# First attention of a decoder on one core: where row maxima, small biases and shift columns are made, and when the query stack is turned again

## The edit

- The maxima are reduced by VectorE straight into the query stack's maximum column in fp16 (`maximum`); the float32 tile `nm`, the copy, and the remainder of its rounding (`stack_maxima`) are gone; the second maximum column stays zero, and the scores' shift is the rounded maximum.
- The biases of tau and delta come in by a matmul of ones with rows of bf16 parts, in PSUM (`sum_tau_delta`), so that `take_td` is one instruction. The table of bias parts becomes 32 columns wider.
- The two shift columns of the key stack are written by GpSimd (`stack_deltas`) and not by VectorE; `turn_keys` waits for them.
- TensorE turns the query stack again ahead of the projections 5, 6 and 7, where 5 and 6 stood before it; VectorE copies the turned stack (`copy_again`) before it takes the queries (`take_q`).

```diff
--- before.py
+++ after.py
@@ -243,7 +243,7 @@
 
 
 BIAS_AT, BIAS_COLS = columns([
-    ("a_v", D), ("a_out", D), ("a_q", D), ("a_k", D), ("a_td", 2 * H),
+    ("a_v", D), ("a_out", D), ("a_td", 2 * H), ("a_q", D), ("a_k", D),
     ("x_q", D), ("x_kv", 2 * D), ("x_out", D), ("router", E0), ("l_b", D),
     ("l_s", 3), ("log_temp", 1)])
 
@@ -269,8 +269,8 @@
         mid = ctx.enter_context(nc.sbuf_tensor("fold_mid", [P, 2 * KT * TAPS * D], F32))
         lb = ctx.enter_context(nc.sbuf_tensor("fold_lb", [P, 2 * KT * 3 * P], F32))
         cb = ctx.enter_context(nc.sbuf_tensor("fold_cb", [P, 2 * KT * P], F32))
-        thirds = [ctx.enter_context(nc.sbuf_tensor(f"fold_third{k}", [P, 2 * D], BF16)) for k in range(3)]
-        left = ctx.enter_context(nc.sbuf_tensor("fold_left", [P, 2 * D], F32))
+        thirds = [ctx.enter_context(nc.sbuf_tensor(f"fold_third{k}", [P, 2 * D + 2 * H], BF16)) for k in range(3)]
+        left = ctx.enter_context(nc.sbuf_tensor("fold_left", [P, 2 * D + 2 * H], F32))
         banks = mem.banks
         first = WB_AT["x_q"][0]
 
@@ -415,7 +415,7 @@
                 dve.tensor_tensor(mem.w_v[1][:, :], mem.w("a_v"), mem.w_v[0][:, :], ALU.subtract)
 
                 order = Order(dve, sig["dve_step"])
-                both, parts, here = mem.bias[:, 0:2 * D], mem.bias_parts[:, :], mem.const("ident")
+                both, parts, here = mem.bias[:, 0:2 * D + 2 * H], mem.bias_parts[:, :], mem.const("ident")
                 order.step(dve.tensor_copy(thirds[0][:, :], both))
                 order.wait()
                 order.step(dve.tensor_tensor(left[:, :], both, thirds[0][:, :], ALU.subtract))
@@ -587,7 +587,6 @@
 
             u.on = u.kf
             u.td = sb("td", NT * 2 * H)
-            u.nm = sb("nm", NT * H)
             u.q_t, u.k_t = sb("q_t", HP * S, F16), sb("k_t", HP * S, F16)
             u.rec = sb("rec", NT * H)
             u.xp = tiles(mem.x_pad[p][:, :], KT)
@@ -669,11 +668,14 @@
                 def sum_tau_delta(u, i):
 
                     pe.wait_ge(u["td_parts_ready"], i.now)
+                    row = mem.bias_parts[:, 2 * D:2 * D + 2 * H]
+                    pe.matmul(tiles(u.low[:, 0:NT * 2 * H]), mem.ones[:, :],
+                              row.unsqueeze(1).to_broadcast([P, NT, 2 * H]), start=True, stop=False)
                     for t in range(NT):
                         for s in range(2):
                             mm = pe.matmul(u.low[:, (t * 2 + s) * H:(t * 2 + s + 1) * H],
                                            u.td_parts[:, s * S + t * P:s * S + (t + 1) * P], mem.const("quarters"),
-                                           start=True, stop=True)
+                                           start=False, stop=t == NT - 1 and s == 1)
                     mm.then_inc(u["td_made"], 1)
 
                 def turn_queries(u, i, t):
@@ -683,6 +685,7 @@
 
                 def turn_keys(u, i, t):
                     pe.wait_ge(u["k_stack_ready"], i.now)
+                    pe.wait_ge(u["deltas_stacked"], i.now)
                     pe.wait_ge(u[f"q_t_ready{t}"], i.now)
                     transpose_stack(pe, mem, (u.high, u.low)[t], u.k_stack, t).then_inc(u[f"k_t_made{t}"], 1)
 
@@ -708,7 +711,7 @@
 
                 def turn_again(u, i):
 
-                    pe.wait_ge(u["neg_max_ready"], i.now)
+                    pe.wait_ge(u["max_taken"], i.count(8, 8))
                     transpose_stack(pe, mem, u.low, u.q_stack, 1).then_inc(u["q_again_made1"], 1)
                     transpose_stack(pe, mem, u.high, u.q_stack, 0).then_inc(u["q_again_made0"], 1)
 
@@ -821,11 +824,10 @@
                     if w:
                         project_qk(w, j, 4)
                         sum_tau_delta(w, j)
-                        project_qk(w, j, 5)
-                        project_qk(w, j, 6)
                     turn_again(u, i)
                     if w:
-                        project_qk(w, j, 7)
+                        for n in (5, 6, 7):
+                            project_qk(w, j, n)
                     columns_of_scores(u, i, w, j, w_before, 0)
                     if w_before:
                         output(other(u), w_before, 0)
@@ -977,6 +979,18 @@
                     for r in (0, 2 * DH):
                         ins = pool.tensor_copy(u.kst[:, :, r:r + DH], heads(u.kf[:, :]))
                     ins.then_inc(u["k_hi"], 1)
+
+                def stack_deltas(u, i):
+
+                    deltas = u.td_v[:, :, 1, :]
+                    kd = u.k_stack[:, :].rearrange("p (t h c) -> p t h c", t=NT, c=STACK)
+                    pool.wait_ge(u["td_ready"], i.now)
+                    settle(pool, sig)
+                    pool.tensor_copy(kd[:, :, :, C_DELTA], deltas).then_inc(u["delta_hi"], 1)
+                    pool.wait_ge(u["delta_hi"], i.now)
+                    settle(pool, sig)
+                    pool.tensor_tensor(kd[:, :, :, C_DELTA + 1], deltas, kd[:, :, :, C_DELTA], ALU.subtract
+                                       ).then_inc(u["deltas_stacked"], 1)
 
                 order = Order(pool, sig["pool_step"])
 
@@ -1011,12 +1025,14 @@
                         convolve(twins[1], j, part)
                         if part == 0:
                             high_keys(w, j)
+                            stack_deltas(w, j)
                     order.restart()
 
                 def half(u, i, w, j, w_before, v):
                     for part in range(4):
                         if w and part == 2:
                             high_keys(w, j)
+                            stack_deltas(w, j)
                         if v:
                             convolve(u, v, part)
                     order.restart()
@@ -1046,21 +1062,16 @@
 
                 def take_td(u, i):
                     dve.wait_ge(u["td_made"], i.now)
-                    for t in range(NT):
-                        ins = dve.tensor_tensor(tiles(u.td[:, :])[:, t, :], u.low[:, t * 2 * H:(t + 1) * 2 * H],
-                                                mem.row("a_td"), ALU.add)
-                    order.step(ins)
-                    order.wait()
-
-                    dve.tensor_scalar(u.td[:, :], u.td[:, :], -85.0, None, ALU.max).then_inc(u["td_logits"], 1)
+                    dve.tensor_scalar(u.td[:, :], u.low[:, 0:NT * 2 * H], -85.0, None, ALU.max
+                                      ).then_inc(u["td_logits"], 1)
 
                 def scale_queries(u, i):
 
                     dve.wait_ge(u["td_exp"], i.now)
                     order.step(dve.tensor_scalar(u.td[:, :], u.td[:, :], 1.0, None, ALU.add))
                     order.wait()
-                    order.step(dve.reciprocal(u.td[:, :], u.td[:, :]))
-                    order.wait()
+                    dve.reciprocal(u.td[:, :], u.td[:, :]).then_inc(u["td_ready"], 1)
+                    dve.wait_ge(u["td_ready"], i.now)
                     dve.wait_ge(u["q_ready"], i.now)
                     for t in range(NT):
                         ins = dve.scalar_tensor_tensor(
@@ -1072,13 +1083,8 @@
                 def stack_keys(u, i):
 
                     dve.wait_ge(u["k_hi"], i.now)
-                    dve.tensor_tensor(u.kst[:, :, DH:2 * DH], heads(u.kf[:, :]), u.kst[:, :, 0:DH], ALU.subtract)
-                    deltas = u.td_v[:, :, 1, :]
-                    kd = u.k_stack[:, :].rearrange("p (t h c) -> p t h c", t=NT, c=STACK)
-                    order.step(dve.tensor_copy(kd[:, :, :, C_DELTA], deltas))
-                    order.wait()
-                    dve.tensor_tensor(kd[:, :, :, C_DELTA + 1], deltas, kd[:, :, :, C_DELTA],
-                                      ALU.subtract).then_inc(u["k_stack_ready"], 1)
+                    dve.tensor_tensor(u.kst[:, :, DH:2 * DH], heads(u.kf[:, :]), u.kst[:, :, 0:DH], ALU.subtract
+                                      ).then_inc(u["k_stack_ready"], 1)
 
                 def stack_queries(u, i):
 
@@ -1100,16 +1106,9 @@
                     t, cp = divmod(s, 4)
                     dve.wait_ge(u["rows_made"], i.count(8, s + 1))
                     at = t * H + 4 * cp
-                    dve.tensor_reduce(u.nm[:, at:at + 4].rearrange("q (c p) -> q p c", p=2),
+                    dve.tensor_reduce(u.qst[:, at:at + 4, C_MAX].rearrange("q (c p) -> q p c", p=2),
                                       u.rows_pair[s % 2].rearrange("q (p c k) -> q p c k", p=2, c=2), AX.X, ALU.max,
                                       negate=True).then_inc(u["max_taken"], 1)
-
-                def stack_maxima(u, i):
-                    dve.wait_ge(u["max_taken"], i.count(8, 8))
-                    order.step(dve.tensor_copy(u.qst[:, :, C_MAX], u.nm[:, :]))
-                    order.wait()
-                    dve.tensor_tensor(u.qst[:, :, C_MAX + 1], u.nm[:, :], u.qst[:, :, C_MAX],
-                                      ALU.subtract).then_inc(u["neg_max_ready"], 1)
 
                 def copy_again(u, i):
                     dve.wait_ge(u["q_again_made1"], i.now)
```

(10 more changed lines are left out.)

## The computation

```python
q_in = linear(x, Wq_w, Wq_b).transpose(0, 2, 1)
Q3 = conv1d(q_in, convq_w, convq_b, (1, 1))
Q = linear(concat([q_in, Q3], 1).transpose(0, 2, 1), qproj_w, qproj_b)   # K likewise
V = linear(x, Wv_w, Wv_b)
tau   = sigmoid(conv1d(gelu(conv1d(x_conv, tau1_w, tau1_b, groups=D)), tau2_w, tau2_b))
delta = sigmoid(conv1d(gelu(conv1d(x_conv, del1_w, del1_b, groups=D)), del2_w, del2_b))
scores = einsum('bhqd,bhkd->bhqk', Q, K) / sqrt(DK)
scores = scores * tau[..., None] + delta[:, :, None, :]
attn = softmax(scores, axis=-1)
out = linear(einsum('bhqk,bhkd->bhqd', attn, V), out_w, out_b)
```

## Where the time went without the edit

| | |
|---|---|
| time, median of 3 (lowest to highest) | 2374.84 us (2374.06 to 2378.29) |
| profiled execution, span | 2373.4 us |
| PE busy | 2118.5 us (89%) |
| DVE busy | 1581.6 us (67%) |
| ACT busy | 1269.2 us (53%) |
| POOL busy | 1081.7 us (46%) |
| mean granted TensorE clock | 0.955 of full speed |

### One profiled run, no edit

One profiled execution on the slowest core, in us unless ns is written; L12 is line 12 of the kernel. 1 busy time (PEld: TensorE's weight loads), 2 busy tenths in 40 slices (PEclk: granted clock), 3 DMA queues, 4 the chain that ended last, 5 costly groups with the idle time before them and its releaser, 6 DMA issues. The chain is left out here.

```text
span 2373.4 us, 47648 instructions
## 1 busy us (share of the span) xinstructions
PE 2118.5 (89%) x17582; PEld 1476.8 (62%) x17582; DVE 1581.6 (67%) x3079; ACT 1269.2 (53%) x2058; POOL 1081.7 (46%) x1228
## 2 busy tenths in 40 slices
PE   7899999996886599979999979953999999999998
PEld 5566666663664378855666658831676676676675
DVE  5788888885897655547888746676555555555553
ACT  2466666663443366536666645432655655655643
POOL 2878888851220122126666214302455355355352
PEclk9899999998998699999999999976999999999999
DMA  5000000000002233311011000042444344345332
GB/s 229 1 2 1 0 0 0 0 1 6 9 8 71 94 116 120 115 45 37 27 27 27 1 13 21 11 142 78 107 105 103 84 108 106 78 108 110 73 83 27
DMA packets 66920, 136.03 MB, mean 57 GB/s; under 512 B 11200, under 2 KB 52368, under 8 KB 59920
## 3 DMA queue, kind: packets, MB, share of 16 engines
q1 hardware_dynamic: 37264, 87.65, 10.6%
q0 software_dynamic: 29568, 47.21, 10.1%
HBM read 100.22 MB, written 34.60 MB: 57 GB/s over the span
## 5 line engine op out<-in xcount | busy, mean ns | idle before, releaser
L3407 ACT ACTIVATE f_h<-bank,f_b 128x512 f32<-128x512 f32 x256 | 176.2, 688 | 275.1 <-PE bank L176 268.4
L3450 DVE TENSOR_TENSOR f_hidlo<-f_h,f_hidhi 128x512 f16<-128x512 f32 x256 | 177.2, 693 | 164.5 <-ACT f_hidhi L3408 160.4
L176 PE MATMUL ring<-f_w2hi,f_hidhi 128*128 128x256 f16 x1024 | 280.0, 273 | 5.9 <-DVE f_hidlo L3450 3.7
L176 PE MATMUL ring<-f_w2lo,f_hidhi 128*128 128x256 f16 x1024 | 280.0, 273 | 0.0
L176 PE MATMUL ring<-f_w2hi,f_hidlo 128*128 128x256 f16 x1024 | 279.9, 273 | 0.0
L3507 POOL DMA_INDIRECT out<-f_y,f_to_row x128 | 203.3, 1588 | 98.2 <-DVE f_y L3465 52.2
L176 PE MATMUL bank<-f_xthi,f_w1hi 128*128 128x512 f16 x512 | 194.1, 379 | 0.3 <-DVE f_xtlo L3428 0.3
L176 PE MATMUL bank<-f_xtlo,f_w1hi 128*128 128x512 f16 x512 | 194.0, 379 | 0.0
L176 PE MATMUL bank<-f_xthi,f_w1lo 128*128 128x512 f16 x512 | 194.0, 379 | 0.0
L3408 ACT ACTIVATE f_hidhi<-bank,f_b 128x512 f16<-128x512 f32 x256 | 174.4, 681 | 0.0
L3492 POOL DMA_INDIRECT f_xg<-tokens,f_from_row x128 | 148.8, 1163 | 47.9 <-issue 34.6
(11 more groups left out here) (627 smaller groups left out, 6064.2 us busy)
## 6 DMA issues: line engine op xcount, KB each, us to landing
f_raw<-in_e_w SPq DMA_DIRECT2D x32, 1024.0 KB
c_raw<-in_e_w SPq DMA_DIRECT2D x16, 1024.0 KB
slots_out<-c_y SPq DMA_DIRECT2D x40, 128.0 KB, 4.1
x<-in_x SPq DMA_DIRECT2D x1, 4096.0 KB
tokens<-c_xn SPq DMA_DIRECT2D x16, 256.0 KB, 2.4
tokens<-f_xn SPq DMA_DIRECT2D x16, 256.0 KB, 2.7
out<-x SPq DMA_DIRECT2D x1, 4096.0 KB, 15.2
wb<-in_wb SPq DMA_DIRECT2D x1, 3096.0 KB, 31.8
```

The costliest lines, as they stand in the source:

```text
L176: mm = pe.matmul(out, left[a], right[b], start=first and n == 0, stop=last and n == 2)
L3407: act.activation(h32[n % 4][:, :], src, ACT.Gelu_apprx_tanh, bias=bias).then_inc(sig["h_full"], 1)
L3450: dve.tensor_tensor(hid_v[1][:, it, at], h32[n % 4][:, :], hid_v[0][:, it, at], ALU.subtract).then_inc(sig["h_lo"], 1)
```

## Forecast, written ahead of the run

TensorE was taken as the bound of the first attention. Waits of 17.4 us at most, less 1.5 for the bias matmuls, gave 15.9, of which 14.5 was taken: 2360 us, range 2352 to 2369.

## Timing with the edit

About level: a run takes 0.46% less time than it did.

The kernel with the change took 2365.24 us (median of 4 runs, 2364.19 to 2367.79) against 2375.32 us (2374.06 to 2378.29): a ratio of 0.9954, 95% interval 0.9940 to 0.9968, so 10.1 us or 0.46% faster. Its profiled execution took 2366.27 us, with a span of 2364.5 us, 8.9 us shorter than the profiled span before; what follows is read from these two executions.

The account below looks back on a forecast made before the run.

Parts of the forecast that it names:

- TensorE is the bound, and only gaps in its order pay: First attention: TensorE is busy 28.63 of a steady 30.0 us half, so gain comes only from gaps in its order.
- Sum of the waits that close, 17.4 us, less 1.5 for the bias matmul, and 14.5 us taken: TensorE's waits, 7.1, 6.9, 2.3 and 1.1 us, close at most; 1.5 us of added matmuls leave 15.9, shaded to 14.5.
- GpSimd has room, and its convolutions are needed only microseconds after they end: GpSimd, idle some 5.5 of 30 us per half, can take two small operations; its convolutions are needed some microseconds later.
- The wait for the keys closes, 3.1 us of it in the first half: Before the second score columns: VectorE takes the keys at once, so TensorE's wait of 6.9 us in all closes.
- The shift columns' move closes the wait for the turned queries: Two columns, 1.32 and 1.37 us per half, leave VectorE for GpSimd; TensorE's 7.1 us wait for the turned queries closes.
- The turn no longer stands behind the maxima's copy and subtraction: The query stack's second turn is freed of them; TensorE waits 2.3 us for maxima, 1.1 for the stack turned again.
- The counter-case, GpSimd holding up VectorE's operations by 1 us in every half: GpSimd's new operations and displaced convolutions delay VectorE where TensorE needs it: about 2376 us; within 0.2% was given 0.09.

## Looking back

### Why the prediction was right in its direction and too large in its sum

The forecast was 2360 us, 14.8 us faster; measured were 10.1 us. **The main cause of the gain:** in the 14 steady halves (a half is the stretch for one of the 16 entries; the first and the last stand apart) TensorE no longer waits for VectorE's copy of the turned queries (7.1 us before) and for the keys that VectorE takes (3.7 us), and a half is 28.83 us and not 29.87: 14.5 us. **The main cause of the shortfall:** in the first half the change makes GpSimd wait 5.40 us for a value that VectorE makes, with the convolutions behind it; the half takes 36.97 us and not 31.51.

- *TensorE is the bound, and only gaps in its order pay.* Right in the main. In the half shown VectorE lost 4.3 us of work; over the 14 halves TensorE lost 11.6 us of idle time and 2.9 us of busy time. With the maxima, the order and the bias of the change but the shift columns on VectorE, a half was 28.94 us, only 0.11 us more: in the kernel after TensorE is busy for 28.3 of 28.83 us, so little is left to gain from its gaps.
- *Sum of the waits that close, 17.4 us, less 1.5 for the bias matmul, and 14.5 us taken.* The steady halves gave just 14.5 us, and that is luck. Of the 17.4 us only some 10.8 lay in the steady halves, 3.1 were one wait in the first half, and 3.4 lay behind the steady halves, in the last entry's. The 10.8 us closed, but 3.7 us came in their place, for the stack of the next queries. The rest of the 14.5 us is smaller gaps and shorter busy time, which the sum did not have. The last 3.4 us (2.3 for the maxima, 1.1 for the stack turned again) hardly closed: 1.7 and 1.1 us are left, since there no projection of a next entry stands between. The bias matmul was sized right by the run that took it out: 0.09 us per half.
- *GpSimd has room, and its convolutions are needed only microseconds after they end.* This is the step that failed. It was read in a steady half, where it holds: GpSimd writes the columns there without a wait. The waits were read from 99 us on, and the front lies ahead of that. In the front the order is another: one entry's shift columns stand ahead of three quarters of the next entry's convolutions, and the sigmoid they wait for comes late. It is not GpSimd's work (1.26 us for the two operations there) but its waiting. With the two operations moved behind one more part of the convolution and nothing else changed, the kernel took 2357.41 us, 19.6 us faster than the kernel before in the same runs, and the first half 28.56 us.
- *The wait for the keys closes, 3.1 us of it in the first half.* It did, down to 0.6 us, and the kernel after with the shift columns put back on VectorE shows what that is worth: a first half of 26.93 us, 4.6 us less than before, of which 2.4 are idle time of TensorE and 2.2 busy time, at a granted clock of 1.00 and not 0.89. In the change the loss of 10.0 us (36.97 against 26.93) hides this. Part of the loss is the clock: behind the idle 5.70 us TensorE's 16 matmuls of tau and delta took 1.94 us and not 1.07, and the granted clock from 100 to 124 us was 0.79; it was 1.00 with the two operations moved. That part is not the same everywhere: four other kernels in which GpSimd waited 5.4 to 5.7 us had 0.88 to 0.90 in this stretch and first halves of 34.8 to 36.6 us, a fifth 0.79 and 37.6 us.
- *The shift columns' move closes the wait for the turned queries.* Only half right. On the kernel before, this move alone shortened a half by 0.91 us; but put back on VectorE in the kernel after, it lengthened one by only 0.11 us. The parts are substitutes: each brings VectorE in time for TensorE, and the second finds nearly nothing left. The prediction gave each wait to one part and could not see this.
- *The turn no longer stands behind the maxima's copy and subtraction.* Right that the two belong together, but in the kernel before these two instructions cost nothing in the steady halves, since projections 5 and 6 covered them, and no wait for them is listed there. In the kernel after, with both the maxima and the turn as before, a half took 29.02 us, with the turn alone as before 29.03. With the turn ahead and the maxima in two steps it took 30.28 us and the kernel 2382.23 us, slower than before: nine of the 14 halves had a wait of 1.17 to 1.34 us, four of them the slower clock behind it.
- *The counter-case, GpSimd holding up VectorE's operations by 1 us in every half.* It did not come: with the shift columns on GpSimd a half is 28.83 us, with all else equal and the columns on VectorE 28.94. Holds there still are, but short ones in the half shown: an operation of VectorE's on tau and delta took 0.66 us beside one of GpSimd's additions, and 0.20 us in the front while GpSimd stood waiting.

### What to carry to other kernels

Before work goes to an idle engine, ask what the work waits for, and follow the engine's order in every place where it is issued, the front and the tail too, and read the waits in each of them apart; an engine with 5 us to spare has none while it stands at a semaphore with other work behind it. Gains of several parts that feed the same bound don't add: take them one by one, out of the new kernel and into the old. Where TensorE has few gaps, a wait of 1.2 us put into its stream may cost 2.8 us, as in four of nine halves here, by the clock that falls behind it.

### What the runs showed of the hardware

- TensorE's clock fell behind some waits of only 1.2 us in a stream that was otherwise full: with the maxima in two steps and the turn ahead, the projections' starts went from 0.11 to 0.22 us apart in four of the nine halves with such a wait, and were 0.11 us apart again 3.5 to 4.3 us behind its end. These four halves took 31.8 to 32.1 us; the other five took 30.1 to 30.4 us. Gaps of 0.3 to 0.6 us in the kernel before left it at 1.00. What tells the four from the other five stays open. The Trainium skill, page "TensorE: Matmul & The Clock Gate", section "What's actually happening", names the same two rates, 1.2 and 2.4 GHz; the spacings in this trace agree.
- A small VectorE operation on SBUF took 0.2 to 0.3 us or up to 1.38 us, in the same place of the program, by whether GpSimd was then in one of its additions (mostly 1.27 us each, at most 1.8). The clearest pair is one instruction at the same moment of two kernels. In the kernel with the change GpSimd stands waiting at 79.28 us; with its two operations moved behind one more convolution part it is in an addition that began at 79.16 us:
```profile
79.28 0.20 DVE L1071 TENSOR_SCALAR a_td<-a_td 128x64 f32<-128x64 f32 x1 [0.32 <-ACT a_td L902]
79.28 1.19 DVE L1072 TENSOR_SCALAR a_td<-a_td 128x64 f32<-128x64 f32 x1 [0.32 <-ACT a_td L902]
```
  The subtraction for the second shift column is another: 1.37 us in the kernel before, 0.30 us with VectorE's work earlier. The Trainium skill, "GPSIMD Engine Reference", section "Key points", says that the two engines share SBUF interfaces and contend when VectorE works in a 2-port performance mode or has two SBUF inputs. The subtraction has two, and this case's trace agrees. The operation at 79.28 us and the cast of the first shift column (1.32 us) have one and were held too; in which mode they ran, no trace here shows.
- The cast of the queries' high parts, 128x1024 to fp16 from 512 columns read twice, took 1.05 us on ScalarE and 0.68 us on VectorE (medians of 16, in two kernels; the longest on VectorE took 1.50 us).
